# A graph layer's first pass: a group's norm spread over the next group's strips, with GpSimd doing the wide steps

### What is the reference?

```python
def reference(x, adj, ...):
    x = layernorm(x + L0(x, adj))        # the first pass
    x = layernorm(x + L1(x, adj, ...))   # the second pass
    return x

def L0(x, A):
    Ax = A @ x
    outer = 0.01 * sum(x * Ax, axis=1, keepdims=True)
    return 1.0 - 0.1 * x - outer

def layernorm(x):
    return (x - mean(x)) / sqrt(var(x) + 1e-5)     # over the 64 features
```

### What was edited?

- The norm of groups 0 to 6 is no longer done in one piece at the group's end. VectorE does three short pieces of it among the strips of the next group: the sum of the row products and the shift ahead of strip 1, the count of signs and the mean ahead of strip 5, the variance ahead of strip 9. GpSimd does the wide steps between them: a multiply by 0.9 and an add, a subtraction, a square, the power, the last multiply. The last group's norm stays in one piece on VectorE.
- The store of a group's h stands behind strip 24 of the next group in ScalarE's order.
- A tile's `pair` is copied behind the second strip of the tile before it; tile 0's ahead of the copies of the weights.
- VectorE's product goes back into the half of PSUM that it read, and `weighed` is gone; its strips no longer wait for one another. `signs` has two buffers. The norm's `sq` has a tile of its own.
- x comes on two queues: parts 0 and 1 on SyncE's, parts 2 and 3 on ScalarE's. The 13 loads of the weights are issued by GpSimd.
- A group's 32 strips are written out in a row, where before there was an inner loop of 8.

```diff
-        weighed = sb("weighed", [P, STRIP], F32)
-        signs = sb("signs", [P, STRIP], BF16)
+        signs = sb("signs", [P, 2, STRIP], BF16)
+        sq = sb("sq", [P, LNG, D], F32)
...
-                for part in range(4):
+                for part in range(2):
+                    load_x(sp, part)
...
+                pool.dma_start(wstage[0:D, 0, :], v["w_gat"]).then_inc(s_w, 16)
...
-                with pool.Fori(0, GROUPS) as grp:
+                pool.wait_ge(s_xt, XG)
+                with pool.Fori(0, GROUPS - 1) as grp:
+                    chain = Chain(pool, s_pc, grp * 3)
+                    hg, wide = h[:, bass.ds(grp * LNG, LNG), 1:], [P, LNG, D]
+                    chain.after(nc.gpsimd.tensor_tensor(out=sq[:, :, :], in0=hg,
+                                                        in1=keep_x[:, 0:1].unsqueeze(2).to_broadcast(wide),
+                                                        op=ALU.mult))
+                    pool.wait_ge(s_shift, grp + 1)
+                    nc.gpsimd.tensor_tensor(out=sq[:, :, :], in0=sq[:, :, :],
+                                            in1=lsum[:, 1, :].unsqueeze(2).to_broadcast(wide),
+                                            op=ALU.add).then_inc(s_shifted, 1)
+                    pool.wait_ge(s_mean, grp + 1)
...
+                    chain.after(nc.gpsimd.tensor_tensor(out=hg, in0=sq[:, :, :],
+                                                        in1=lsum[:, 1, :].unsqueeze(2).to_broadcast(wide),
+                                                        op=ALU.subtract))
...
+                    nc.gpsimd.tensor_tensor(out=sq[:, :, :], in0=hg, in1=hg, op=ALU.mult).then_inc(s_sq, 1)
                     pool.wait_ge(s_var, grp + 1)
...
+                    nc.gpsimd.tensor_tensor(out=hg, in0=hg, in1=lsum[:, 3, :].unsqueeze(2).to_broadcast(wide),
+                                            op=ALU.mult).then_inc(s_ln, 1)
...
+                def sign_group(grp, first, last):
+
+                    for i in range(LNG * SPT):
+                        unit = grp * (LNG * SPT) + i
+                        act.wait_ge(s_strip[i % RING], (grp * BODIES + i // RING + 1) * 16)
+                        if not (first and i < 2):
+                            act.wait_ge(s_sign, unit - 1)
+                        nc.scalar.activation(signs[:, i % 2, :], ring[:, i % RING, :], ACT.Sign,
+                                             accum_out=row_signs[:, bass.ds(unit, 1)]).then_inc(s_sign, 1)
+                        if i % SPT == 1 and not (last and i // SPT == LNG - 1):
+                            make_pair(grp * LNG + i // SPT + 1, i // SPT + 1)
+                        if i == 24 and not first:
+                            store_h(grp - 1)
...
+                def shift(grp, chain):
+                    outer_sum(grp, chain).then_inc(s_shift, 1)
+
+                def mean(grp, chain):
+                    count_signs(grp).then_inc(s_counted, 1)
+                    dve.wait_ge(s_shifted, grp + 1)
+                    chain.after(nc.vector.tensor_reduce(row_sum, sq[:, :, :], AX, ALU.add))
+                    nc.vector.tensor_scalar(lsum[:, 1, :], row_sum, 1.0 / D, None, ALU.mult).then_inc(s_mean, 1)
+
+                def variance(grp, chain):
+                    dve.wait_ge(s_sq, grp + 1)
+                    chain.after(nc.vector.tensor_reduce(row_sum, sq[:, :, :], AX, ALU.add))
+                    nc.vector.tensor_scalar(lsum[:, 2, :], row_sum, 1.0 / D, EPS, ALU.mult, ALU.add).then_inc(s_var, 1)
...
+                AT = {1: shift, 5: mean, 9: variance}
...
+                        if not first and i in AT:
+                            AT[i](grp - 1, chain)
...
-                            dve.wait_ge(s_gram_free, unit + 2)
-                            nc.vector.scalar_tensor_tensor(
-                                out=weighed[:, :], in0=ring[:, slot, :], scalar=1.0,
...
+                        nc.vector.scalar_tensor_tensor(
+                            out=gram, in0=ring[:, i % RING, :], scalar=1.0, in1=gram, op0=ALU.mult, op1=ALU.mult,
```

More of the change, by code:

```diff
@@ L264, in _ @@
+                pool.wait_ge(s_var, GROUPS)
+                nc.gpsimd.tensor_tensor(out=lsum[:, 3, :], in0=lsum[:, 2, :], in1=power[:, 0:LNG],
+                                        op=ALU.pow).then_inc(s_rstd, 1)
             @block.scalar
             def _(act):
[L266 to L270 removed]
@@ L271, in _ @@
-                act.dma_start(wstage[0:D, 14:20:2, :], v["w_hh_e"].rearrange(gate_view, t=3)).then_inc(s_w, 16)
-                act.dma_start(wstage[0:D, 15:20:2, :], v["w_hh_n"].rearrange(gate_view, t=3)).then_inc(s_w, 16)
-                act.dma_start(wstage[0:D, 20:23, :], v["w_ih_n"].rearrange(gate_view, t=3)).then_inc(s_w, 16)
-                with nc.allow_non_contiguous_dma(reason="a few hundred floats, once"):
-                    act.dma_start(a12[:, :], v["a_gat"].rearrange("(m d) o -> d (m o)", m=2)).then_inc(s_w, 16)
-                    for half, (ih, hh) in enumerate(((v["b_ih_e"], v["b_hh_e"]), (v["b_ih_n"], v["b_hh_n"]))):
-                        for which, b in enumerate((ih, hh)):
-                            act.dma_start(bias[D * half:D * half + D, which, :],
-                                          b.rearrange("(t n) -> n t", t=3)).then_inc(s_w, 16)
+                for part in range(2, 4):
+                    load_x(act, part)
@@ L282, in _, with make_pair @@
                     nc.scalar.copy(blocks(high2, 4 * q), banked(q % 4)).then_inc(s_hi, 1)
+                def make_pair(tile, t):
+                    act.wait_ge(s_pair_free, tile + 1)
+                    cols = bass.ds(tile * P, P)
+                    for part, src in ((0, high2), (1, low2)):
+                        half = slice(D * part, D * part + D)
+                        nc.scalar.copy(pair[half, t % 2, :], src[half, cols].bitcast(F32)).then_inc(s_pair, 1)
+                assert TPB % 2 == 0
+                act.wait_ge(s_hi, XG)
+                act.wait_ge(s_low, XG)
+                make_pair(0, 0)
                 act.wait_ge(s_wt, 1)
@@ L309, in store_h @@
                     act.wait_ge(s_ln, grp + 1)
+                    act.wait_ge(s_counted, grp + 1)
                     act.dma_start(scratch.rearrange("(c p) d -> p c d", p=P)[:, at, :],
                                   h[:, at, :]).then_inc(s_scr, 16)
-                def make_pair(tile, t):
-                    act.wait_ge(s_pair_free, tile + 1)
-                    cols = bass.ds(tile * P, P)
-                    for part, src in ((0, high2), (1, low2)):
-                        half = slice(D * part, D * part + D)
-                        nc.scalar.copy(pair[half, t % 2, :], src[half, cols].bitcast(F32)).then_inc(s_pair, 1)
```

123 lines of the change are left out of this document (67 added, 56 removed).

### Where does the old version spend its time?

One profiled execution on the slowest core, in us unless ns is written; L12 is line 12 of the kernel. 1 busy time (PEld: TensorE's weight loads), 2 busy tenths in 40 slices (PEclk: granted clock), 3 DMA queues, 4 the chain that ended last, 5 costly groups with the idle time before them and its releaser, 6 DMA issues. The chain is left out here.

```text
span 1769.1 us, 24167 instructions
## 1 busy us (share of the span) xinstructions
PE 1475.4 (83%) x6262; PEld 772.9 (44%) x6262; DVE 1433.4 (81%) x1461; ACT 1163.9 (66%) x1347; POOL 132.2 (7%) x171
## 2 busy tenths in 40 slices
PE   7868686868687786807999999999999999999994
PEld 6545454546455554502434434443344334434442
DVE  4979797988889797927788888887888888888983
ACT  6868686868687776806665666665656666666661
POOL 1000000000000000001011111111111111111110
PEclk9989898989999898958999999999999999999996
DMA  9989798998979797998999999999999999999980
GB/s 290 422 330 411 324 418 345 375 390 338 420 323 412 319 411 301 378 199 211 307 300 302 286 287 303 311 289 278 291 302 289 284 300 310 288 285 291 321 189 10
DMA packets 368307, 550.23 MB, mean 311 GB/s; under 512 B 73376, under 2 KB 335520, under 8 KB 335520
## 3 DMA queue, kind: packets, MB, share of 16 engines
q1 hardware_dynamic: 192720, 409.01, 67.6%
q10 hardware_dynamic: 175568, 140.99, 32.3%
HBM read 545.72 MB, written 4.23 MB: 311 GB/s over the span
## 5 line engine op out<-in xcount | busy, mean ns | idle before, releaser
L956 ACT ACTIVATE mask<-at 128x2048 fp32r<-128x2048 uint32 x256 | 488.7, 1909 | 276.3 <-PE ps L1055 129.0
L467 DVE SCALAR_TENSOR_TENSOR weighed<-ring,ps 128x2048 f32<-128x2048 f32 x256 | 585.7, 2288 | 91.1 <-PE ps L403 60.0
L718 DVE STREAM_TRANSPOSE at<-ring 128x2048 f32<-128x2048 f32 x256 | 577.7, 2289 | 21.7 <-POOL ring L679 12.1
L402 PE MATMUL ps<-high,pair 128*128 128x512 f32 x1024 | 438.7, 428 | 174.7 <-ACT pair L319 88.7
L1044 PE MATMUL ps<-at,h 128*64 128x512 f32 x2048 | 506.2, 609 | 76.5 <-DVE at L718 52.1
L334 ACT ACTIVATE signs<-ring 128x2048 bf16<-128x2048 f32 x256 | 489.4, 1912 | 53.4 <-ACTq L339 51.9
L403 PE MATMUL ps<-low,pair 128*128 128x512 f32 x1024 | 411.1, 401 | 0.0
L402 PEld LDWEIGHTS ps<-high,pair 128*128 128x128 f32 x1024 | 198.4, 194 | 313.5 <-DVE weighed L467 185.6
L1055 PE MATMUL ps<-mask,parts 128*128 128x512 f32 x1024 | 307.5, 422 | 10.1 <-ACT mask L956 10.1
L1055 PEld LDWEIGHTS ps<-mask,parts 128*128 128x128 f32 x1024 | 173.2, 189 | 243.5 <-issue 157.1
L1044 PEld LDWEIGHTS ps<-at,h 128*64 128x64 f32 x2048 | 131.5, 137 | 303.1 <-issue 237.6
(11 more groups left out here) (132 smaller groups left out, 674.5 us busy)
## 6 DMA issues: line engine op xcount, KB each, us to landing
ring<-in_adj SPq DMA_DIRECT2D x256, 1024.0 KB, 7.4
ring<-in_adj SPq DMA_DIRECT2D x264, 512.0 KB, 11.2
ring<-in_adj ACTq DMA_DIRECT2D x248, 512.0 KB, 14.0
h_rows<-h ACTq DMA_DIRECT2D x8, 260.0 KB, 4.1
h<-h_rows ACTq DMA_DIRECT2D x16, 130.0 KB, 4.6
stage<-h_rows ACTq DMA_DIRECT2D x16, 130.0 KB, 17.8
h<-in_x SPq DMA_DIRECT2D x4, 512.0 KB, 8.4
nat<-h_rows ACTq DMA_DIRECT2D x16, 128.0 KB, 14.8
```

The source lines that it names most:

```text
L402: nc.tensor.matmul(o, pair[:, t % 2, :], high2[:, cols], start=True, stop=False)
L467: nc.vector.scalar_tensor_tensor(out=weighed[:, :], in0=ring[:, slot, :], scalar=1.0, in1=ps[:, slot % 2, :, :].rearrange("p b n -> p (b n ...
L718: nc.vector.transpose(b["at"][:, slot, :, :].rearrange("p c (f q) -> p f c q", q=Q), raw[:, :, HC * part:HC * part + HC, :]).then_inc(s["t ...
L956: nc.scalar.activation(b["mask"][:, half % 2, :, :].rearrange("p c i -> p (c i)"), b["at"][:, half % 4, :, :].rearrange("p c i -> p (c i)" ...
```

### How long did it take before?

| | us |
|---|---|
| median of 3 runs | 1770.46 |
| lowest and highest | 1766.76, 1775.65 |
| the profiled execution | 1771.51 |
| its span, first to last instruction | 1769.1 |
| VectorE busy in the span | 1433.4 |
| TensorE busy in the span | 1475.4 |

### What was expected?

The prediction took the DMA engines, nearly level with VectorE, to bound the first pass, with both losing time at group boundaries. -63.4 (boundaries) + 3.5 (stores) = -60, so 1771.5 - 60 = 1711 us; 80 percent range 1692 to 1742.

### Faster or slower?

The kernel now needs 4.3% less time.

| | before | changed |
|---|---|---|
| median | 1768.61 us (1764.04 to 1775.65, 4 runs) | 1694.34 us (1693.49 to 1695.7, 4 runs) |
| the profiled execution, its span | 1771.51, 1769.1 us | 1693.61, 1691.4 us |
| ratio of the times | | 0.957, 95% interval 0.953 to 0.962 |

Medians from here on are over undisturbed executions, some of the chips used later having disturbed others.

The account below looks back on a forecast made before the run.

Parts of the forecast that it names:

- The group ends: Seven 10 us stretches after groups in the first pass, their bytes moved at 412 GB/s instead: 63.4 us removed.
- The stores: Seven stores of h now sent beside strips: 0.5 us each extra, 3.5 us in all added.
- VectorE's strip: First-pass strip without its wait: about 2.30 us instead of 2.43; further gain is waiting for strips, so none counted.
- the floor: First pass: loads by themselves end at 677 us at 412 GB/s, so the DMA is last or level with VectorE.
- the dips go too: Rival, first pass: 422 GB/s held throughout, about 12 us more gained, 1699 or some 1695 us; chance 0.07.
- The start: Before the first strip: x on two queues, weights on GpSimd's queue and the earlier pair copy change nothing, zero taken.
- the weights come late: Rival, at the start: slow GpSimd issues put the first product 12 us late, 10 lost, 1721 us; chance 0.15.
- GpSimd: Norm's wide steps among the next group's strips: about 1.54 us per 512 columns, hidden; sign of right 1.1 to 2 us.
- Writing over the product: VectorE's strips writing into PSUM: zero cost taken; as a slow rival 4.42 us a strip, 2200 us, chance 0.06.
- The pauses pay for the rate: Rival, first pass: 412 GB/s holds only because the DMA rests 10 us in 92; time stays 1771; chance 0.05.
- The end: After the last strip: norm, store, units and h's way back move as a block with its load; nothing gained or lost.
- The checks: First-pass signs: low slices gone, 400 to 424 GB/s, full clock, last strip 680 to 688 us; wrong: first strip after 38.

Follow-up runs that it names:

- strips wait: Changed kernel, but every strip on VectorE waits again for the end of the strip before it, product still into PSUM: median 1701.3 us.
- norm at once, old chain: Changed kernel with the whole norm on VectorE at each group's end, h stored right behind the last strip, pairs copied at tile heads: 1748.7 us.
- norm at once, store late, pairs ahead: Changed kernel with the whole norm on VectorE at every group's end: 1723.6 us; with each strip also waiting for the one before: 1759.0 us.
- the doubled store: Changed kernel with all of x on SyncE's queue and h of groups 0 to 6 stored a second time into an unread array: 1698.1 us.
- late loads: Changed kernel, but SyncE issues each strip's load four strips later than it could: 1709.7 us.

### Why was the forecast near, and where it failed?

The passes of six kernels, in us, divide the 87 us:

| | strips wait | strips don't |
|---|---|---|
| norm at once, old chain | 723.1 (before) | 699.0 |
| norm at once, store late, pairs ahead | 703.4 | 671.9 |
| norm spread, store late, pairs ahead | 654.6 | 635.7, 633.2 |

(In the kernel before the product also went to SBUF and `signs` was one tile; the other five write into PSUM and have two.)

- **The group ends: right, a little low.** Down the right column, where the strips are alike, the boundary goes: 699.0 less 635.7 or 633.2, 63 to 66 us, of which the chain over ScalarE has 27 and the norm 36 to 39. The prediction had 63.4 - 3.5 = 59.9. The pauses of the earlier trace rows carried it. (The left column gives 68.5, but its first kernel has other strips: 2.43 us from one to the next into SBUF, where the two below it need 2.49 into PSUM.)
- **The stores: right in kind, high.** 0.5 each beyond their bytes was taken; the doubled store cost nothing beyond them.
- **VectorE's strip: too fast, and its gain taken for nothing.** The prediction had strips at 2.30 us without the wait (2.42 came on average) and 33 us to spare, and called it waiting for strips. Along the bottom row the lost wait brought 19 to 21 us. **The step that failed is the floor: "The loads by themselves end at about 14 + 268.4 MB / 412 GB/s".** 412 was not what the DMA engines can do in these stretches, but what they did while VectorE, at 2.43 us a strip, freed slots only just in time: in the kernel before no wait of a strip is put down to a load, so VectorE was the slower of the two, and not the DMA as the prediction read it. The changed kernel ran at 422 GB/s over 482 us, by which the loads need 15 us less. The trace had the hint in the earlier trace rows, 422 over the first group, and the earlier trace rows, plateaus of 420 to 424 between dips. What misled was the DMA share, 1.00 there: it is 1.01 at 412 GB/s with late loads and 1.02 at 422. The rival "the dips go too" had this at 12 us and a chance of 0.07; it should have been part of the forecast, since the change takes away the wait that made the dips.
- **The start: wrong.** Zero was taken, and 11.1 us came. The argument that the engines and the 256-byte rows limit x was right for x without the ring's rows (its last part landed at 14.9 us with the ring behind it, before at 14.7 on one queue), and left out what follows x on SyncE's queue: with half of x gone, the ring's 8 KB rows start earlier and take turns with what is left of the other half. That something is left is the work of the weights beside it; without them x landed at 12.3 us. The rival "the weights come late" had nearly the price (10 us) and the wrong load: the weights were issued by 9.8 us and landed by 18.6, and what came late was x.
- **GpSimd: right.** A wide step takes 1.05 us, under the 1.1 to 2 given, and no strip waits for one.
- **Writing over the product: near nothing, as taken.** 2306 ns against 2288. Where each strip waits for the one before, 2.49 us from strip to strip against 2.43; the accumulator's read takes 0.14 us in place of 0.08.
- **The pauses pay for the rate: fell.** 422 GB/s for 482 us without a pause. The Trainium skill is not of one mind here: the 358 GB/s of "DMA: Bandwidth & Descriptors" is called in "Perfetto Trace Analysis", section "Engine Utilization" (under "Roofline"), the share of a core whose neighbour reads too, with about 435 GB/s, set by the 16 DMA engines, for a core alone. The trace is near the second, with 422.
- **The end: right as a block.** From the last strip's end to the second pass there are 52 us in place of 47, and 46 to 56 over all kernels. But the prediction tied this tail to the last strip's load, and from that landing it is 54.7 us, before 56.7, and 54.7 to 58.8 over all kernels. The last strip ended 9.7 us after its load had landed before, where VectorE was last, and 2.5 after it in the changed kernel. So the 5.1 are no loss, but a part of what the pass seems to gain.
- **The checks:** the seven slices came as said, the rate (416 to 422) and the clock from 52 us on (from 35 to 47 us it was 5 GB/s and 0.72), and VectorE's last strip at 679.9 for 680 to 688. The first strip after 38 us was named as a sign of error, and was one. VectorE's idle time names TensorE (23.5 of 37.3 us), not loads: strips and loads are nearly level, and the loads come last only once the ring's stock is used up.

So the forecast was near in part by luck. By the four differences named with the result, 27 us more were gained in the pass than forecast, 11 and 5 went at its ends, and 6 more came from the second pass, as spread. Along the path that the prediction took, the loads, the last strip's load landed at 677.4 us, before at 746.5: 69 us earlier, where the sum had 60. The prediction's own numbers did not agree on this: its 757 us for VectorE's last strip before, less 60, is 697, while its floor was 677 and its sign 680 to 688. And the floor was met by two errors, loads 15 us faster than taken and a start that was late: with x on one queue the last load landed at 666.9.

### What carries over to other kernels?

When a stretch runs below the best plateau of the same stream, ask which engine frees its buffers, and whether that engine ever waits for a load: a reader that is only just as fast as the transfer keeps the queue short, and the rate falls although the DMA engines read as busy. What a pause of such a reader costs is read from the time it has to spare over a whole group, not from its fastest strip. And a transfer that others wait for should not share the DMA engines with one of long rows on another queue; start the long one behind it, on the same queue or with a wait.

### What did the runs show of the hardware?

- Two queues with waiting work are served row for row: 148 rows of 256 bytes beside 146 of 8192 in 3 us. The last of x, 0.5 MB, landed after 27.4 us with the weights beside it and the ring's loads behind, after 13.5 without the ring's loads, and after 11.0 without the weights.
- Issuing a transfer is not of fixed length. On ScalarE 0.63 us became 5.70 when x's rows stood before it in the queue (at 4 us, ahead of the ring's rows), and up to 6.48 behind earlier weights whose rows took turns with the ring's (at 23 us, when x had landed); the engine did nothing else meanwhile. What the long issues wait for, no run shows.
- A full DMA share does not tell that the rate is the highest: 1.01 at 411 and 412 GB/s, 1.02 at 422. Of the 8192-byte packets that began between 118 and 600 us, 1.8 to 2.1% took over 400 ns in the kernels with the short queue (before, loads later, strips wait), and 0.01% in the changed kernel; the mean fell from 319 or 320 ns to 312. What the long packets wait for, no run shows.
- A store of 1,024 runs of 260 bytes that lands after 4.1 us alone and after 22.8 us behind full queues cost, beside loads, only its bytes.
- VectorE strips that write over their operand in PSUM follow one another after 2.21 us at best, with the accumulator's read (0.14 us) beside the next strip; with a wait for the strip before it is 2.49.
